# Two transformer layers with routed experts on one core: a new order of steps around the change of layer, and the stacked q of two batches made by PE

### What is the reference?

```python
def _L0_ffn_ref(x, Wr, br, W1, b1, W2, b2):       # 8 experts, each token goes to one
    probs = jax.nn.softmax(tokens @ Wr + br, axis=-1)
    expert = jnp.argmax(probs, axis=-1)
    h = jax.nn.relu(jnp.einsum('td,edh->teh', tokens, W1) + b1[None])
    y = jnp.einsum('teh,ehd->ted', h, W2) + b2[None]
    ...
    return (out * max_prob).reshape(x.shape)

# x: 4 batches x 512 tokens x 128; context: 77 keys; 16 heads of 8 dims; layer 1 has a mask of 512 x 77
x = x + jnp.tanh(g_xattn[0]) * _L0_xattn_ref(_layernorm(x, axis=-1), ctx_1024, ...)   # q and k rotated
x = x + jnp.tanh(g_ffn[0]) * _L0_ffn_ref(_layernorm(x, axis=-1), ...)
x = x + jnp.tanh(g_xattn[1]) * _L1_xattn_ref(_layernorm(x, axis=-1), ctx_1024, ctx_1024, mask_SxS2_ik0, ...)
x = x + jnp.tanh(g_ffn[1]) * _L1_ffn_ref(_layernorm(x, axis=-1), ...)                 # silu, top 2 of 8 experts
return x
```

### What does the change do?

All steps of the second layer come 9 earlier (`SECOND` 102 to 93), the first layer's second part of expert tiles 4 earlier. The last batch's tail of each layer is packed into fewer steps. The second layer's fronts get steps of their own, and the gathers their own stage, ahead of the additions. Keys, values and their masks of the second layer are made earlier. For batches 4 and 5 the stacked q is made by PE: four products (two matmuls each, high and low part) with matrices of zeros and ones, copied out of PSUM by ACT and DVE in turn; SP's 32 transfers for them go. For the final additions and stores, the addition comes 4 steps and the store 5 steps after the load, where both came 2 after it. The zero fill of the first layer's routed rows takes its zeros from 128 columns of `xt`, in pieces of 512 bytes, and the second of the two fills moves to step 14.

```diff
--- before.py
+++ after.py
@@ -56,8 +56,7 @@
 BLOCKS = REGION // P
 EXPERT_BLOCKS = PART_TOKENS // P
 DUMMY = E * BLOCKS
-FILL = (DUMMY + TILES[0]) * D // 3
-FILL_AT = 1
+FILL_AT = [1, 14]
 PAY = D + 2
 ROW = [D, PAY]
 FW = [2 * HID + D + HC, 3 * HID]
@@ -87,34 +86,57 @@
 
 
 AT = {
-    "results": -30, "stats": -26, "normalise": -25, "bias": 9, "turn": -22, "project": -20, "high": -19, "low": -19,
+    "gather": 0, "results": 0, "stats": -26, "normalise": -25, "bias": 9, "maxima": -12, "turn": -22, "project": -20, "high": -19, "low": -19,
     "split": -3, "augment": -2, "weigh0": 5, "weigh1": 9, "weigh2": 13, "sums": 13, "den": 15, "widen": 15, "rden": 17,
     "output": 18, "stats2": 19, "normalise2": 23, "turn2": 23, "router": 25, "route_exp": 26, "ranks": 28,
     "plan": 30, "scatter0": 29, "scatter1": 31, "scatter2": 34, "scatter3": 35,
 }
-MAX_FIRST = -12
-MAX_UNITS = [1, 2, 2, 2, 1, 2, 2, 2, 1, 1]
-FRONT = {"results", "stats", "normalise", "turn", "project", "high", "low"}
+TAIL = {
+    "den": 14, "widen": 14, "rden": 15, "output": 16, "stats2": 17, "normalise2": 18, "turn2": 19, "router": 20, "route_exp": 21,
+    "ranks": 22, "plan": 23, "scatter0": 23, "scatter1": 23, "scatter2": 24, "scatter3": 24,
+}
+LAST = NS * (NB - 1)
+SECOND = 93
+RETURNED_FRONT = [
+    {"gather": 70, "results": 77, "stats": 77, "normalise": 78, "turn": 79, "project": 80, "high": 81, "low": 81, "spread": 82, "maxima": 83,
+     "split": 91, "augment": 91},
+    {"gather": 73, "results": 82, "stats": 82, "normalise": 83, "turn": 85, "project": 87, "high": 88, "low": 88, "spread": 90},
+    {"gather": 90, "results": 97, "stats": 97, "normalise": 98, "turn": 99, "project": 100, "high": 101, "low": 101},
+    {"gather": 93, "results": 101},
+]
+K_COPIES, Q_COPIES = (6, 4), (1, 0)
+BY_PE = [NB, NB + 1]
+UNITS = [1, 2, 2, 2, 1, 2, 2, 2, 1, 1]
+UNITS_ALONE = [2] * 8
+FRONT = {"stats", "normalise", "turn", "project", "high", "low"}
 SECOND_FRONT = 6
-LAST = NS * (NB - 1)
-SECOND = 102
-TILE_AT = [51, 74, SECOND + 51, SECOND + 76]
+TILE_AT = [51, 70, SECOND + 51, SECOND + 77]
 WEIGHTS_AHEAD, ROWS_AHEAD = 5, 7
 RETURN_AT = TILE_AT[2] + TILES[2] + LAG_OUT + 4
 END = TILE_AT[3] + TILES[3] + LAG_OUT
-STEPS = range(AT["results"], END + 2 * NB + 1)
+STEPS = range(AT["stats"], END + 2 * NB + 1)
 
 KEYS_AT = [-21, LAST + 12]
-KEYS_SPREAD_AT = [-18, LAST + 34]
-VALUES_AT = [[-2, -1, 0], [LAST + 35, LAST + 37, LAST + 39]]
-BLOCKS_AT = [-17, LAST + 37]
+KEYS_SPREAD_AT = [-18, LAST + 14]
+VALUES_AT = [[-2, -1, 0], [LAST + 26, LAST + 28, LAST + 30]]
+BLOCKS_BY_ACT_AT = [-17, LAST + 25]
+BLOCKS_BY_DVE_AT = [-17, LAST + 27]
 SET_UP_AT = -14
 MASK_AT = -5
 
 
 def at_step(n, stage):
     l, b = divmod(n, NB)
-    return SECOND * l + (SECOND_FRONT if b == 1 and stage in FRONT else NS * b) + AT[stage]
+    if l and stage in RETURNED_FRONT[b]:
+        return RETURNED_FRONT[b][stage]
+    if l == 0 and b == 1 and stage in FRONT:
+        return SECOND_FRONT + AT[stage]
+    return SECOND * l + NS * b + (TAIL[stage] if b == NB - 1 and stage in TAIL else AT[stage])
+
+
+def spreads_by_pe(k):
+
+    return [n for n in BY_PE if at_step(n, "spread") == k]
 
 
 def due(stage, k):
@@ -131,9 +153,10 @@
 
     found = []
     for n in range(LAYERS * NB):
-        i = k - SECOND * (n // NB) - NS * (n % NB) - MAX_FIRST
-        if 0 <= i < len(MAX_UNITS):
-            found += [(n, sum(MAX_UNITS[:i]) + u) for u in range(MAX_UNITS[i])]
+        units = UNITS_ALONE if n == NB else UNITS
+        i = k - at_step(n, "maxima")
+        if 0 <= i < len(units):
+            found += [(n, sum(units[:i]) + u) for u in range(units[i])]
     return found
 
 
...
@@ -309,6 +332,7 @@
         s_vb = sem("s_vb")
         var1, rstd1_ok, nrm_ok, nrmT_ok, nT_ok = sem("var1"), sem("rstd1_ok"), sem("nrm_ok"), sem("nrmT_ok"), sem("nT_ok")
         rot_ok, q_ok, qh_ok, ql_ok, qspread = sem("rot_ok"), sem("q_ok"), sem("qh_ok"), sem("ql_ok"), [[sem(f"qspread{i}_{g}") for g in range(GROUPS)] for i in range(3)]
+        q_turn, q_even, q_odd = sem("q_turn"), sem("q_even"), sem("q_odd")
         augt_ok, augt_tr, augT_ok = sem("augt_ok"), sem("augt_tr"), sem("augT_ok")
         mask_tr, maskT_ok = sem("mask_tr"), sem("maskT_ok")
         sc_full, exp_ok, pv_ok, nd_ok = sem("sc_full"), sem("exp_ok"), sem("pv_ok"), sem("nd_ok")
@@ -333,6 +357,10 @@
         def pay_rows(n):
 
             return slice((n % 2) * TPB, (n % 2 + 1) * TPB)
+
+        def by_dma(n):
+
+            return len([m for m in range(n % 3, n + 1, 3) if m not in BY_PE])
 
         def score_tile(s):
 
@@ -446,13 +474,13 @@
 
             def load_rows(p, t):
                 j = FIRST[p] + t
+                if t % SLOTS == 0:
+                    rows_from[p].update(offsets(p, 1, t, min(SLOTS, TILES[p] - t), (DUMMY + (0 if p // 2 else TILES[p] - 1)) * P * ROW[p // 2]))
                 if t == 0:
                     for n in range(PART_NB * p, PART_NB * (p + 1)):
                         sp.wait_ge(scattered[n], 16 * TPB * CHOICES[p // 2])
                     if p // 2:
                         sp.wait_ge(padded[p], 16 * (E + 1))
-                if t % SLOTS == 0:
-                    rows_from[p].update(offsets(p, 1, t, min(SLOTS, TILES[p] - t), (DUMMY + (0 if p // 2 else TILES[p] - 1)) * P * ROW[p // 2]))
                 if j >= ROWS:
                     sp.wait_ge(*returned(j - ROWS))
                 sp.dma_start(rows_of(j)[:, 0:ROW[p // 2]], tile_rows(p, t)).then_inc(r_ld[j % ROWS], 16)
@@ -489,7 +517,7 @@
                 for b in range(NB):
                     if k == return_at(b):
                         load_results(b)
-                    if k == return_at(b) + 2:
+                    if k == return_at(b) + 5:
                         store(b)
                 for p in range(PARTS):
                     planned = at_step(PART_NB * p + PART_NB - 1, "plan")
@@ -502,7 +530,8 @@
                         if k == TILE_AT[p] + max(-1, t - ROWS_AHEAD):
                             load_rows(p, t)
                 for n in due("low", k):
-                    spread_q(n)
+                    if n not in BY_PE:
+                        spread_q(n)
                     if n == 1:
                         sp.dma_start(w[1][:, :], w_in[1]).then_inc(ld_w[1], 16)
                         dummy_rows()
...
@@ -608,7 +637,7 @@
                 for i in range(TPB):
                     for n in due(f"scatter{i}", k):
                         scatter(n, i)
-                for n in due("results", k):
+                for n in due("gather", k):
                     if n >= NB:
                         gather(n - NB)
                 for p, t in tile_steps(k):
@@ -624,8 +653,8 @@
 
             act.wait_ge(s_select, 1)
             act.wait_ge(ld_id, 16)
-            for c in range(2):
-                nc.scalar.activation(select[:, c, :, 2 * c:2 * c + 2, :], bcast(ident.rearrange("p (g r) -> p g r", g=GROUPS), 2, 2), ACT.Copy).then_inc(s_select, 1)
+            for pair in (select[:, :, 6:8, :], select[:, :, 1:4:2, :]):
+                nc.scalar.activation(pair, bcast(ident.rearrange("p (g r) -> p g r", g=GROUPS), 2, 2), ACT.Copy).then_inc(s_select, 1)
 
             def copy_nT(n):
                 act.wait_ge(nrmT_ok, n + 1)
@@ -633,10 +662,20 @@
 
             def high_q(n):
                 act.wait_ge(q_ok, n + 1)
-                if n >= 2:
+                if n - 2 in BY_PE:
+                    act.wait_ge(q_even, 2 * (BY_PE.index(n - 2) + 1))
+                    act.wait_ge(q_odd, 2 * (BY_PE.index(n - 2) + 1))
+                elif n >= 2:
                     for g in range(GROUPS):
-                        act.wait_ge(qspread[(n - 2) % 3][g], 64 * ((n - 2) // 3 + 1))
+                        act.wait_ge(qspread[(n - 2) % 3][g], 64 * by_dma(n - 2))
                 nc.scalar.activation(qhl[0][n % 2][:, :], qr1[:, :], ACT.Copy).then_inc(qh_ok, 1)
+
+            def take_even(n):
+
+                act.wait_ge(sc_full, NS * (n - 2))
+                for i, g in enumerate(range(0, GROUPS, 2)):
+                    act.wait_ge(q_turn, 2 * BY_PE.index(n) + i + 1)
+                    nc.scalar.activation(qs[n % 3][:, g, :], ps_t[:, :], ACT.Copy).then_inc(q_even, 1)
 
             def copy_augT(n):
                 act.wait_ge(augt_tr, n + 1)
@@ -719,13 +758,13 @@
             def fill_rows(p):
 
                 act.wait_ge(s_zero, 1)
-                act.dma_start(routed[p].rearrange("k c -> (k c)").rearrange("(p h f) -> p h f", p=P, f=FILL), bcast(zeros, 1, 3)).then_inc(filled[p], 16)
+                act.dma_start(routed[p].rearrange("(k p) c -> p k c", p=P), bcast(zeros, 1, DUMMY + TILES[p])).then_inc(filled[p], 16)
 
             for k in STEPS:
                 for n, s in score_tiles(k):
                     exps(n, s)
-                if k == FILL_AT:
-                    for p in range(PARTS // 2):
+                for p in range(PARTS // 2):
+                    if k == FILL_AT[p]:
                         fill_rows(p)
```

(52 more changed lines are left out.)

### What did one profiled run look like?

How to read it: one execution, slowest core, us unless ns; L and a number is a source line. 1 busy time by engine, 2 the same in 40 slices (tenths; PEclk the granted TensorE clock), 3 DMA queues, 4 the chain that set the end, 5 groups by cost and what they waited for, 6 DMA issues and landing times. The chain is left out here.

```text
span 459.4 us, 6854 instructions
## 1 busy us (share of the span) xinstructions
PE 329.0 (72%) x2066; PEld 242.4 (53%) x2066; DVE 254.7 (55%) x846; ACT 157.0 (34%) x370; POOL 153.5 (33%) x172
## 2 busy tenths in 40 slices
PE   0659766998969873668603999999659778397780
PEld 0328433554536862567402756654428777296770
DVE  4658752878465673545505667775546575154452
ACT  1231342454532432233001454545324344254350
POOL 5210110114240333401023311147433777745360
PEclk9956897999985997678955999999859899889895
DMA  7324998120044848355430222101638789589834
GB/s 273 98 72 127 411 400 289 48 53 13 19 155 123 241 148 265 101 150 140 110 79 14 53 64 63 29 16 38 178 110 255 203 235 255 210 237 315 256 146 137
DMA packets 46404, 70.42 MB, mean 153 GB/s; under 512 B 7933, under 2 KB 28419, under 8 KB 45600
## 3 DMA queue, kind: packets, MB, share of 16 engines
q1 hardware_dynamic: 41904, 52.24, 39.1%
q10 hardware_dynamic: 944, 11.41, 6.1%
q0 software_dynamic: 3520, 6.34, 4.2%
HBM read 40.66 MB, written 21.81 MB: 136 GB/s over the span
## 5 line engine op out<-in xcount | busy, mean ns | idle before, releaser
L947 PE MATMUL ps_s<-xT,fw 128*128 128x128 f32 x488 | 77.1, 301 | 13.4 <-DVE xT L1285 12.9
L652 ACT ACTIVATE probs<-ps_s 103x512 f32<-103x512 f32 (+1 forms) x96 | 56.1, 596 | 62.3 <-PE ps_s L856 61.0
L947 PEld LDWEIGHTS ps_s<-xT,fw 128*128 128x128 f32 x488 | 68.7, 214 | 16.5 <-DVE xT L1285 15.1
L1136 DVE TENSOR_REDUCE negm<-ps_a 128x4 f32<-128x308 f32 x128 | 54.7, 470 | 28.9 <-PE ps_a L836 27.6
L558 POOL DMA_INDIRECT routed<-pay,slot x48 | 47.7, 994 | 65.7 <-DVE slot L1245 46.4
L576 POOL DMA_INDIRECT expert_out<-xt x46 | 45.7, 994 | 30.1 <-ACT xt L717 25.2
L836 PE MATMUL ps_a<-ks,qs 128*128 128x308 f32 x128 | 41.6, 362 | 13.3 <-DMA qs<-qhl 7.5
L855 PE MATMUL ps_s<-qs,ks 128*103 128x512 f32 (+1 forms) x96 | 45.8, 477 | 2.0 <-ACT augT L645 1.2
L1275 DVE SCALAR_TENSOR_TENSOR qr<-qr,ps_s 128x256 f32<-128x256 f32 x46 | 19.2, 418 | 41.2 <-ACT qr L707 41.2
L532 POOL TENSOR_SCALAR ve<-mv 128x4 f32<-128x4 f32 x16 | 3.7, 229 | 111.5 <-DVE mv L1086 111.5
L836 PEld LDWEIGHTS ps_a<-ks,qs 128*128 128x128 f32 x128 | 27.1, 212 | 22.8 <-DMA qs<-qhl 8.3
(11 more groups left out here) (156 smaller groups left out, 561.5 us busy)
## 6 DMA issues: line engine op xcount, KB each, us to landing
fw<-f_in SPq DMA_DIRECT2D x46, 384.0 KB, 5.1
routed<-fw ACTq DMA_DIRECT2D x2, 5568.0 KB, 24.7
fw<-f_in SPq DMA_DIRECT2D x30, 321.0 KB, 3.4
qs<-qhl SPq DMA_DIRECT2D x128, 64.0 KB, 2.0
xt<-routed SPq DMA_DIRECT2D x46, 65.0 KB, 3.4
xt<-routed SPq DMA_DIRECT2D x30, 64.0 KB, 2.9
routed<-xt SPq DMA_DIRECT2D x30, 64.0 KB, 2.7
routed<-pad SPq DMA_DIRECT2D x18, 65.0 KB, 2.0
```

The costliest lines, as they stand in the source:

```text
L652: nc.scalar.activation(probs[0:KSIZE[j], s, :], ps_s[(NS * n + s) % SCORE_BANKS][0:KSIZE[j], :], ACT.Exp, scale=SCALE).then_inc(exp_ok, 1)
L947: last = nc.tensor.matmul(up_bank[j % 2][:, c * P:(c + 1) * P], weights_of(j)[:, c * P:(c + 1) * P], xT[j % 2][:, :], start=True, stop=True)
L1136: nc.vector.tensor_reduce(negm[:, i, g * HPG:(g + 1) * HPG], a[:, 0:GK].rearrange("p (h k) -> p h k", h=HPG), AX.X, ALU.max, negate=True). ...
```

### How long did it take before?

| what | value |
|---|---|
| timed runs | 463.35, 466.21, 469.46 us (median 466.21) |
| profiled execution, own time | 461.23 us |
| span of its trace | 459.4 us |
| busy: PE, DVE, ACT, POOL | 329.0, 254.7, 157.0, 153.5 us |
| mean granted clock of PE | 0.855 |
| PE waiting for DVE's maxima (L835), longest | 20.7 us |
| expert matmuls L947, 488 of them | 77.1 us busy |
| copies `qs<-qhl` (L408), 128 of 64 KB | 2.0 us each from issue to landing |

### Did it help?

Run time went down by 7.0%.

| | before | after |
|---|---|---|
| median of 10 runs, us | 464.78 (460.1 to 471.95) | 428.72 (427.87 to 434.01) |
| ratio, 95% interval | 1 | 0.9304 [0.9246, 0.9361] |
| profiled execution, own time, us | 461.23 | 428.69 |
| span of its trace, us | 459.4 | 426.9 |
| mean granted clock of PE | 0.855 | 0.895 |

The kernel became 36 us faster by the medians, and 32.5 us by the spans of the two traces. Some executions of a kernel are slower as a whole, at a lower granted clock, and every ratio in this document leaves them out, so that a ratio is not the quotient of the medians beside it: 0.9304 stands for about 32 us. The work hardly changed: PE is busy 328.6 us (before 329.0), DVE 255.8 (254.7), ACT 159.3 (157.0), POOL 150.1 (153.5). What went is idle time.

A forecast was written before the change was run, and what follows sets the result against it. The prediction took chains between in-order engines, not one busy engine, as the bound. Its terms, 21 + 9 + 3 + 9 - 4 = 38 us off 466, gave 428, perhaps one less: 427 us predicted, range 412 to 443.

The forecast's parts named there:

- the later final additions: Final additions placed later after their loads: may give one more us beyond the summed terms.
- The idle time at the change of layer: Between the layers, PE waits 20.72 us behind SP's copies, late stores, gather and DVE's addition; all 20.7 us come off.
- The idle time during the second part of tiles: First layer's second expert part, PE busy 11.0 of 20 us: earlier gathers and scatter close 9 us of idle time.
- 3 us by clock: Same second part of expert tiles: a steadier PE gives back about 3 us through a higher clock.
- The gap between the second layer's two parts: PE has nothing from 389.2 to 400.4, the last scatter behind stores in POOL's order; packing saves 9 of 11 us.
- The price: 16 added selection matmuls, their copies, and a tighter tail and front, less well hidden by expert tiles: 4 us charged.
- The way in which it might have ended slower: Packed tails and batch 4's front: PE waits some 15 us for each of three chains, about 473 us; chance 0.02.

### Why was the prediction right, and where its terms were not?

The time was forecast at 427 us, 38 us off the median before, and came out at 428.7, 36 us off (the ratio stands for 32). **The main cause is the new order of steps.** With all of the change but PE's copies the kernel took 426.19 us against 467.18 (ratio 0.9112) and on another chip 429.80 against 466.17 (0.9311); the whole change has 0.9304. The new zero fill, which is in all of these, is worth about 3 us of it by itself, and the later final additions, which are in them too, were not run by themselves. The order acts at the change of layer, where DVE waited for gathered rows before it could add them, and PE waited for DVE: 31.4 us of such waits in three additions before, none after. With the addition for the second layer's third batch moved back ahead of the split of the maxima, a wait of 3.28 us came back and the way from the last expert tile to the first score tile grew from 16.2 to 21.0 us.

**The idle time at the change of layer, forecast at 20.7 us: place right, size nearly, cause half wrong.** From the last tile of the first layer to the first score tile of the second the time fell from 34.2 to 16.4 us, so by 17.8. The prediction named two causes, SP's 10 us of copies ahead of the last three stores, and the small room between gather and addition, and said the change takes both away, the first because PE copies q. The first cause was real in the old order: with PE's copies alone the kernel took 454.64 us against 467.18, and with SP's copies merely moved behind the stores 456.12, the same within the noise. It was, for the most part, a matter of place in SP's queue. The new order puts the last stores ahead of batch 5's copies by itself, so there PE's copies had nothing left to take away. In a trace of that order with SP's copies the last stores were issued by 213.85 us and the copies of batch 5 began at 213.95. The step that failed is the credit to PE: the two causes overlap, and the order alone removes both.

**The idle time during the second part of tiles, forecast at 9 us, and 3 us by clock: right in direction, given back next door.** Part 2 went from 36.1 to 25.6 us and the stretch ahead of it from 15.5 to 11.5, so 14.5 us, more than the 12 forecast. At 180 to 200 us PE did 106 matmuls where it had done 51, at a granted clock of 0.82 and 1.00, not 0.50 and 0.67 (0.50 is 1.2 of 2.4 GHz; in the old trace PE had stood idle for 6.5 us up to 180.4). How much of the gain is clock, which was forecast at 3 us, no run separates. But the last batch's packed tail and the keys, values and masks of the second layer now run beside part 1, which took 25.5 us in place of 20.7, with DVE busy 18.6 us of it and not 12.9, and the way to it took 3.0 more; no run moved these alone. Net are 6.7 us.

**The gap between the second layer's two parts, forecast at 9 of 11 us: mis-sized, and the named cause brings nothing.** The forecast had the last batch's scatter stand behind the stores of part 3 in POOL's order, and packed it into earlier steps. The gap shrank from 11.9 to 7.3 us, by 4.6, and in it PE's wait for part 4's first rows from 6.4 to 1.9. With the second layer's tail back in its old steps the gap was 10.1 us and the wait 4.7, but part 3 was 45.9 us long and not 49.8, and the whole kernel took 431.72 us, within 1 us of the kernel after on another chip: what the packed tail saves in the gap it costs in the tiles that it runs beside. What the prediction gave one microsecond, the later final additions, is the likely cause of a larger gain: part 4 fell from 41.3 to 35.1 us. It did so with the old tail too (35.2) and without PE's copies (33.7), so neither is the cause. In the old trace DVE waited for the rows of the final additions in the middle of that part, and PE for DVE behind them:

```profile
416.63 0.69 DVE L1300 TENSOR_TENSOR x<-x,yin 128x512 f32<-128x512 f32 x1 [1.48 <-DMA yin<-expert_out]
...
419.10 0.71 PE L939 MATMUL ps_d<-fw,hid 128*128 128x128 f32 x4 [2.18 <-DVE hid L1277]
...
425.76 0.69 DVE L1300 TENSOR_TENSOR x<-x,yin 128x512 f32<-128x512 f32 x1 [3.72 <-DMA yin<-expert_out]
...
428.21 1.22 PE L939 MATMUL ps_n<-fw,hid 128*128 128x128 f32 x4 [4.41 <-DVE hid L1277]
```

Of PE's 6.6 us of such waits 0.4 is left after. No run moved the final additions alone.

**The price, forecast at 4 us for the added copies and the tighter tail and front: too low.** Part 1 and the way to it gave back 7.8 us, the score tiles of the second layer 4.7, part 3 4.0: 16.5 us. Not all of that is shown to be the price: some is work that stood elsewhere before (DVE has 212 operations among the second layer's score tiles, where it had 200) or a lower clock (0.86 in part 3, before 0.92), and only the 3.9 us of part 3 were undone by a run, the one with the second layer's tail in its old steps. It was made up by what was not forecast: 4.6 us in the first layer, 6.2 in part 4 and 1.7 ahead of part 3, 12.5 us together. The three forecast gains came to 17.8 + 14.5 + 4.6 = 36.9 us, so the traces add up to 36.9 + 12.5 - 16.5 - 0.4 at the end = 32.5 us. PE's copies themselves cost 3.3 to 3.5 us in the trace between the last tile and the first score tile (16.2 against 12.9 us on one chip), because those of batch 5 stand on DVE between batch 4's maxima and their split. The total hit by luck: these errors cancelled, and not every term was good.

**The gain in the first layer was missed.** The prediction gave the new zero fill nothing. With the new fill alone the kernel took 458.20 us, ratio 0.9933 [0.988, 0.9986], about 3 us. In the old trace POOL wrote 3712 columns of zeros in 3.18 us, and the first layer norm of DVE beside it took 3.77 us in place of 1.12; PE's first transposes wait for it, and the first score tile came at 43.8 and not 40.7 us. Later PE waited 6.24 us for copies of q that landed late while both fills were in flight, and 1.9 us at most with the new fill. Whether all of the 4.6 us up to the end of the first layer's score tiles is the fill's stays open.

**The way in which it might have ended slower did not come.** It needed some 15 us for each of three tight chains, so 45 us and all the gains with it. The stretches that grew, whatever the cause, grew by 16.5 us together.

### What carries over to other kernels?

Where an engine that issues transfers works through them in order, look first at what stands behind a burst of them: moving 16 copies behind the last stores gained as much, within the noise (456.12 and 454.64 us from 467.18), as computing the copies on another engine. Give the reader of a gather other work between the producer's last step and its own, and check the gain by whole stretches, for a packed chain gives back beside itself what it saves at its end. When two fixes are made for one wait, try each alone; here one of them sufficed, and the other added 3.3 us to the stretch that it was to shorten.

### What did the runs show of the hardware that was not expected?

A write of zeros by POOL held up DVE. With POOL's memset of 128x3712 from 7.02 to 10.20 us, four DVE operations of 128x128 took between 327 and 3200 ns each, 3.77 us together; with a memset of 0.19 us at the same place they took 1.12 us together. The Trainium skill has this in "SBUF — State Buffer", section "SBUF: two separate sides": a shared pair of ports goes for a whole instruction to whichever starts first, a GpSimd operation or a DVE operation in a mode with two ports, and "the other fully blocks". The rows agree with it: POOL's memset started first, at 7.02 us against 7.09, and DVE's first operation ended at 10.29 us, just behind it. In which mode DVE ran they do not show.

SP needed 0.63 us for each of the copies of 32 partitions (10.04 us for 16, again 10.27 and 10.29 us in other runs), but 0.33 us for a load of a tile's weights or rows and 0.37 us for a store (medians of the trace before). So a copy in 16 pieces took the issuing queue five times as long as one piece needed to land (2.0 us). With the two old zero fills in flight a single copy took up to 2.0 us to issue and up to 10.9 us to land.

The fills in pieces of 512 bytes are no faster as transfers, though the page of the profile has 23.9 us to landing for them and 24.7 for those in long pieces. Each of these is the middle of two. The old fills were issued together, at 45.7 and 46.4 us, and landed 17.1 and 32.4 us later, so both were there after 33 us; the new ones, with 22448 packets on their queue in place of 944, landed 23.5 and 24.3 us after an issue each, one after the other. Between 46 and 60 us the DMA engines moved 419 GB/s before and 290 after. So the time that the new fill saves came from the short memset and, as far as the traces show, from the q copies that no longer wait behind two fills at once.
